# An LSTM step with four separate gates, 32-column recurrent products, and tanh results in PSUM

### Which function is being tuned?

```python
def step(carry, xw_t):                       # 1024 times, one after the other
    prev_h, prev_c = carry
    a = xw_t + prev_h @ Wh                   # [2, 256] @ [256, 1024]
    i, f, o = (jax.nn.sigmoid(a[:, k * 256:(k + 1) * 256]) for k in range(3))
    g = jnp.tanh(a[:, 768:])
    next_c = f * prev_c + i * g
    next_h = o * jnp.tanh(next_c)
    ...
x = x + hs                                   # hs: all next_h
x = x + mixture(x)                           # 2 shared experts, 8 routed, the best 2 of a token weighted
```

### Which lines change?

The gates get a PSUM bank each, and g and i a product, a scan and a tanh each (five tanhs and four gate scans a step, in place of four and three). The tanh results of f, i and c are written to PSUM, that of g to both of its places in SBUF by a repeated read; the sum of o goes to SBUF. Each recurrent product reads the same h columns again and again by a stride of zero, 16 times 2 or 8 times 4 columns, and writes 32 columns; all but the first copy lie in PSUM columns that nothing reads. The number of load and matmul pairs stays 32.

```diff
-        gates = bank("gates", 3)
-        state, up_sh, up_rt, acc_lg, xw_next = (...)
+        gates = bank("gates", 4)
+        up_sh, up_rt, acc_lg, xw_next = (...)
+        parts = [gates[:, q * BANK:q * BANK + HC * PARTS] for q in range(4)]
+        g_sum, i_sum, f_sum = (beside(q, HC * PARTS) for q in (G, I, F))
+        fac = beside(I, HC * 3, 288).rearrange("p (c j) -> p c j", j=3)
+        tf = beside(F, HC, 288)
+        cs = beside(O, HC * 3).rearrange("p (c j) -> p c j", j=3)
+        tc = beside(O, HC, 288)
...
             def lstm(s):                                    # ScalarE
-                activation(tf[:], f_sum..., ACT.Tanh, scale=0.5).then_inc(s_tanh, 1)
-                activation(gi_out, gi_sum..., ACT.Tanh, scale=0.5).then_inc(s_scan, 1)
+                activation(tf, last_of(f_sum), ACT.Tanh, scale=0.5).then_inc(s_tanh, 1)
+                activation(addend[:, :, 0:2], last_of(g_sum)....broadcast_to([P, HC, 2]), ACT.Tanh, scale=0.5).then_inc(s_scan, 1)
+                activation(fac[:, :, 1], last_of(i_sum), ACT.Tanh, scale=0.5).then_inc(s_scan, 1)
...
-                activation(tc[:], cs[:, :, 2], ACT.Tanh, scale=0.5).then_inc(s_tanh, 1)
+                activation(tc, cs[:, :, 2], ACT.Tanh, scale=0.5).then_inc(s_tanh, 1)
...
             def lstm(s):                                    # VectorE
-                summed(f_sum, f_ps, FG).then_inc(s_sum, 1)
-                summed(gi_sum, gi_ps, GI).then_inc(s_sum, 1)
+                summed(f_sum, F).then_inc(s_sum, 1)
+                summed(g_sum, G).then_inc(s_sum, 1)
+                summed(i_sum, I).then_inc(s_sum, 1)
...
-            def low(ps, m0, n):
-                for j in range(n):
+            def copies(q, m, n):
+                at = gates[:, q * BANK:q * BANK + n * APART].rearrange("p (r w) -> p r w", w=APART)
+                return at[:, :, m * B * PARTS:(m + 1) * B * PARTS].rearrange("p r (b j) -> p r b j", j=PARTS)
+            def again(at, n):
+                return at.rearrange("p b (r j) -> p r b j", r=1).broadcast_to([P, n, B, at.shape[2]])
+            def low(q):
+                n = WIDE // B                               # 16
+                for m in range(KC):
                     for c in range(KC):
-                        mm(columns(ps, j)[:, :, 0], wh_lo[...], hh[:, c, :, 1], ...)
+                        mm(copies(q, m, n)[:, :, :, 0:1], wh_lo[...], again(hh[:, c, :, 1:2], n), ...)
...
+            def high(q):                                    # as low, n = 8, columns 0:2, all of hh
...
             def lstm(s):                                    # TensorE
-                low(f_ps, 4, 2)
-                low(gi_ps, 0, 4)
+                low(F)
+                low(G)
+                low(I)
...
-                high(f_ps, 4, 2).then_inc(s_mul, 1)
-                high(gi_ps, 0, 4).then_inc(s_mul, 1)
+                high(F).then_inc(s_mul, 1)
+                high(G).then_inc(s_mul, 1)
+                high(I).then_inc(s_mul, 1)
```

More of the change, by code:

```diff
@@ L23 @@
 GATES = MC * B
-GI, FG, OG = 4 * B, 2 * B, 2 * B
+G, I, F, O = range(4)
 PARTS = 3
+WIDE = 32
+APART = 16
 LO = 2.0 ** 12
@@ L38 @@
 RC = HR // P
-F_OF, GI_OF, O_OF, C_OF = 1, 2, 3, 4
+F_OF, G_OF, I_OF, O_OF, C_OF = 1, 2, 3, 4, 5
 TF_OF, TO_OF, TC_OF = 1, 2, 3
@@ L89, in bank, with beside @@
             return ctx.enter_context(nc.psum_tensor(name, [P, n * BANK], F32))
-        gates = bank("gates", 3)
[L92 to L103, removed]
+        gates = bank("gates", 4)
+        up_sh, up_rt, acc_lg, xw_next = (bank(n) for n in ("up_sh", "up_rt", "acc_lg", "xw_next"))
+        parts = [gates[:, q * BANK:q * BANK + HC * PARTS] for q in range(4)]
+        gif_xw = gates.rearrange("p (q n) -> p q n", n=BANK)[:, G:O, 0:HC * PARTS].rearrange(
+            "p q (c j) -> p q c j", j=PARTS)[:, :, :, PARTS - 1]
+        o_xw = parts[O].rearrange("p (c j) -> p c j", j=PARTS)[:, :, PARTS - 1]
+        def beside(q, n, at=256):
+            return gates[:, q * BANK + at:q * BANK + at + n]
+        g_sum, i_sum, f_sum = (beside(q, HC * PARTS) for q in (G, I, F))
[3 more added lines that the diff above has]
+        tc = beside(O, HC, 288)
         xw_first = [xw_next[:, 0:TT], up_rt[:, 0:TT]]
@@ L147, in cond_resid_kernel @@
         largest = sb("largest", [P, MAX_OF])
-        first_banks = (up_sh, up_rt, xw_next, state)
+        first_banks = (up_sh, up_rt, xw_next, gates[:, O * BANK:(O + 1) * BANK])
         wh_times_lo = xw[:, TS * GATES:TS * GATES + KC * H4].rearrange("p (k n) -> p k n", k=KC)
@@ L151, in cond_resid_kernel @@
         hh = sb("hh", [P, KC, B, 2], F16)
+        h_lo, h_hi = hh[:, :, :, 0], hh[:, :, :, 1]
         h32 = sb("h32", [P, 2, HS, HC])
         seeds = sb("seeds", [P, 2, HS, GATES])
[L155 to L163, removed]
+        part_fac = sb("part_fac", [P, HC, PARTS])
+        o_sum = sb("o_sum", [P, HC * PARTS])
+        addend = sb("addend", [P, HC, 3])
         c_now = sb("c_now", [P, HC])
-        to = sb("to", [P, OG])
-        to1 = sb("to1", [P, OG])
+        to = sb("to", [P, HC])
+        to1 = sb("to1", [P, HC])
         tpart = sb("tpart", [P, NE])
@@ L196, in cond_resid_kernel @@
         s_hhi, s_hlo = sem("h_hi_ready"), sem("h_lo_ready")
-        s_mul, s_sum, s_tanh = sem("f_gi_o_multiplied"), sem("f_gi_o_c_summed"), sem("f_o_c_tanh")
+        s_mul, s_sum, s_tanh = sem("f_g_i_o_multiplied"), sem("f_g_i_o_c_summed"), sem("f_o_c_tanh")
         s_scan = sem("scan_operands_ready")
@@ L320, in _, with last_of @@
                 activation(dst_lo, src, ACT.Identity, scale=by_lo).then_inc(s_hi, 1)
+            def last_of(sums):
+                return sums.rearrange("p (c j) -> p c j", j=PARTS)[:, :, PARTS - 1]
             def lstm(s):
[L324 to L334, removed]
-                activation(tc[:], cs[:, :, 2], ACT.Tanh, scale=0.5).then_inc(s_tanh, 1)
+                act.wait_ge(s_sum, 5 * s + F_OF)
+                activation(tf, last_of(f_sum), ACT.Tanh, scale=0.5).then_inc(s_tanh, 1)
+                act.wait_ge(s_sum, 5 * s + G_OF)
+                activation(addend[:, :, 0:2], last_of(g_sum).rearrange("p (c o) -> p c o", o=1).broadcast_to([P, HC, 2]),
+                           ACT.Tanh, scale=0.5).then_inc(s_scan, 1)
+                act.wait_ge(s_sum, 5 * s + I_OF)
+                activation(fac[:, :, 1], last_of(i_sum), ACT.Tanh, scale=0.5).then_inc(s_scan, 1)
+                act.wait_ge(s_sum, 5 * s + O_OF)
+                activation(to[:], last_of(o_sum[:]), ACT.Tanh, scale=0.5).then_inc(s_tanh, 1)
+                act.wait_ge(s_sum, 5 * s + C_OF)
+                activation(tc, cs[:, :, 2], ACT.Tanh, scale=0.5).then_inc(s_tanh, 1)
             def first_tile(s):
@@ L371, in _ @@
                 first_tile(s)
-            take_back(act, s_sum, 4 * TS)
+            take_back(act, s_sum, 5 * TS)
             take_back(act, s_xwp, len(XW_FIRST))
@@ L389, in _, with of_gif, by_batch @@
             done = [0]
+            def of_gif(columns):
+                return columns.rearrange("p (q c) -> p q c", c=HC)
+            def by_batch(columns):
+                return columns.rearrange("p (k b) -> p k b", b=B)
             def link(ins):
@@ L409, in _ @@
             link(v.memset(part_fac[:, :, 1], 1.0 / LO))
-            link(v.memset(fac_add[:], 1.0))
+            link(v.memset(fac, 1.0))
             link(v.memset(fac[:, :, 0], 0.0))
@@ L431, in _ @@
             link(v.reciprocal(one_unit, unit))
-            link(v.tensor_copy(part_fac[:, :, 2], one_unit.broadcast_to([P, GI])))
+            link(v.tensor_copy(part_fac[:, :, 2], one_unit.broadcast_to([P, HC])))
             dve.wait_ge(s_xw0, 48)
@@ L455, in _ @@
             dve.wait_ge(s_xwc0, MC + 1)
-            v.tensor_copy(gif_xw, xw[:, 0:GI + FG])
-            v.tensor_copy(o_xw, xw[:, GI + FG:GATES]).then_inc(s_hhi, 1)
+            v.tensor_copy(gif_xw, of_gif(xw[:, 0:O * HC]))
+            v.tensor_copy(o_xw, xw[:, O * HC:GATES]).then_inc(s_hhi, 1)
             v.memset(hw0[:], 0.0).then_inc(s_hlo, 1)
@@ L558, in mixture, with summed @@
                     v.tensor_tensor(osb[:], acc.rearrange("p (k t) -> p k t", k=KC), xt[:], ALU.add).then_inc(s_fin, 1)
-            def summed(dst, ps, n):
-                return v.tensor_tensor_scan(dst, part_fac[:, 0:n, :].rearrange("p c j -> p (c j)"), ps, 0.0, ALU.mult, ALU.add)
+            def summed(dst, q):
+                return v.tensor_tensor_scan(dst, part_fac[:].rearrange("p c j -> p (c j)"), parts[q], 0.0, ALU.mult, ALU.add)
             def lstm(s):
                 piece, at = s // HS, s % HS
-                dve.wait_ge(s_mul, 3 * s + F_OF)
-                summed(f_sum, f_ps, FG).then_inc(s_sum, 1)
-                dve.wait_ge(s_mul, 3 * s + GI_OF)
-                summed(gi_sum, gi_ps, GI).then_inc(s_sum, 1)
+                dve.wait_ge(s_mul, 4 * s + F_OF)
+                summed(f_sum, F).then_inc(s_sum, 1)
+                dve.wait_ge(s_mul, 4 * s + G_OF)
```

(56 more changed lines are left out.)

### Where does the old version spend its time?

One profiled execution on the slowest core, in us unless ns is written; L12 is line 12 of the kernel. 1 busy time (PEld: TensorE's weight loads), 2 busy tenths in 40 slices (PEclk: granted clock), 3 DMA queues, 4 the chain that ended last, 5 costly groups with the idle time before them and its releaser, 6 DMA issues. The chain is left out here.

```text
span 2077.8 us, 93588 instructions
## 1 busy us (share of the span) xinstructions
PE 2032.3 (98%) x37356; PEld 1859.7 (90%) x37356; DVE 1725.4 (83%) x13239; ACT 862.3 (42%) x4505; POOL 135.8 (7%) x457
## 2 busy tenths in 40 slices
PE   8999999999999999999999999999999999999998
PEld 7889989899898989989899898998989899898998
DVE  7888888888888888888888888888888888888884
ACT  4554444444444434444444434444344343443432
POOL 0000000000000000000000000000000000000000
PEclk7555555555555555555555555555555555555557
DMA  5000000000000000000000000000000000000000
GB/s 226 3 3 3 3 6 3 6 3 3 5 3 5 3 3 5 3 5 3 5 3 3 6 3 6 3 3 5 3 5 3 5 3 3 5 3 5 3 3 7
DMA packets 7207, 19.72 MB, mean 9 GB/s; under 512 B 1136, under 2 KB 5616, under 8 KB 5872
## 3 DMA queue, kind: packets, MB, share of 16 engines
q1 hardware_dynamic: 6768, 13.73, 1.8%
HBM read 11.63 MB, written 2.10 MB: 7 GB/s over the span
## 5 line engine op out<-in xcount | busy, mean ns | idle before, releaser
L562 DVE TENSOR_TENSOR_SCAN gates<-part_fac,gates 128x12 f32<-128x12 f32 (+1 forms) x3072 | 591.4, 193 | 295.0 <-PE gates L672 247.6
L665 PEld LDWEIGHTS gates<-hh,wh_lo 128*128 128x128 f16 x16384 | 603.6, 105 | 198.5 <-DVE hh L590 168.9
L665 PE MATMUL gates<-hh,wh_lo 128*128 128x2 f16 x16384 | 748.2, 168 | 29.1 <-DVE hh L590 24.1
L672 PE MATMUL gates<-hh,wh_hi 128*128 128x4 f16 x16384 | 690.2, 167 | 3.6 <-DVE hh L603 3.6
L672 PEld LDWEIGHTS gates<-hh,wh_hi 128*128 128x128 f16 x16384 | 595.3, 104 | 4.9 <-DVE hh L603 4.9
L325 ACT ACTIVATE tf<-gates 128x4 f32<-128x4 f32 x1024 | 178.5, 174 | 873.0 <-DVE gates L562 873.0
L679 PE MATMUL up_rt<-xt,rw_sb 128*128 128x128 f32 x1024 | 297.1, 445 | 0.6 <-DVE hid_rt L529 0.5
L685 PE MATMUL acc_lg<-hid_rt,rw_sb 128*128 128x128 f32 x1024 | 296.8, 445 | 0.0
L679 PEld LDWEIGHTS up_rt<-xt,rw_sb 128*128 128x128 f32 x1024 | 230.9, 314 | 1.4 <-DVE hid_rt L529 1.4
L685 PEld LDWEIGHTS acc_lg<-hid_rt,rw_sb 128*128 128x128 f32 x1024 | 230.9, 314 | 0.2 <-DVE hid_rt L529 0.2
L332 ACT ACTIVATE to<-gates 128x4 f32<-128x4 f32 x1024 | 177.7, 174 | 87.2 <-DVE gates L562 6.7
(11 more groups left out here) (129 smaller groups left out, 1817.1 us busy)
## 6 DMA issues: line engine op xcount, KB each, us to landing
rw_sb<-rw SPq DMA_DIRECT2D x2, 2048.0 KB, 22.5
sw_sb<-sw SPq DMA_DIRECT2D x3, 1024.0 KB, 12.9
outT<-osb SPq DMA_DIRECT2D x16, 128.0 KB, 2.2
x_sb<-xT SPq DMA_DIRECT2D x1, 1920.0 KB, 9.4
wh_sb<-wh SPq DMA_DIRECT2D x1, 1024.0 KB, 4.8
wx_sb<-wx SPq DMA_DIRECT2D x1, 1024.0 KB, 7.1
x_sb<-xT SPq DMA_DIRECT2D x1, 128.0 KB, 5.8
eye_sb<-eye SPq DMA_DIRECT2D x1, 64.0 KB, 5.9
```

Source lines behind the costliest of these rows:

```text
L562: return v.tensor_tensor_scan(dst, part_fac[:, 0:n, :].rearrange("p c j -> p (c j)"), ps, 0.0, ALU.mult, ALU.add)
L665: mm(columns(ps, j)[:, :, 0], wh_lo[:, c, (m0 + j) * P:(m0 + j + 1) * P], hh[:, c, :, 1], start=(j == 0 and c == 0), stop=False, skip_grou ...
L672: last = mm(columns(ps, j)[:, :, 0:2], wh_hi[:, c, (m0 + j) * P:(m0 + j + 1) * P], hh[:, c, :, :], start=False, stop=True, skip_group_chec ...
```

### How fast was the old version?

| what | before |
|---|---|
| median of the runs | 2078.11 us |
| profiled execution: time, span | 2079.66 us, 2077.8 us |
| mean granted TensorE clock (1 is 2.4 GHz) | 0.513 |
| TensorE matmul busy, instructions | 2032.3 us (98%), 37356 |
| VectorE busy | 1725.4 us (83%) |
| ScalarE busy | 862.3 us (42%) |
| VectorE scans of the gates (three a step) | 591.4 us, 3072 of 193 ns |
| low products of the recurrence, 128x2 | 16384 of 168 ns |
| high products of the recurrence, 128x4 | 16384 of 167 ns |
| VectorE scans' wait for the high products | 247.6 us |
| low products' weight loads' wait for h | 168.9 us |

### Faster or slower?

Change in run time: -2.7%.

The changed kernel takes 2022.77 us (2021.93 to 2023.59), against 2078.43 us of the kernel before on the same chip: a ratio of 0.9731, 95% interval 0.9719 to 0.9743. That is 55.7 us less, or 0.054 us in each of 1024 steps. The profiled execution took 2023.38 us with a span of 2021.6 us, and its mean granted clock is 0.997 for 0.513 before.

A forecast was written before the change was run, and what follows sets the result against it. The prediction took the chain of one step, repeated 1024 times, as the bound. Clock, separate g and i, and tanh results in PSUM summed to about 0.10 us a step, some 100 us: 1980 us, range 1930 to 2050 us.

The forecast's parts named there:

- 32 columns should hide behind the weight load.: At TensorE's recurrent load and matmul pairs: limited by their issue, so widening each product to 32 columns costs nothing.
- The clock comes up, and gives 0.03 us a step and 0.02 more where TensorE holds a step up.: At TensorE's products: higher clock for most of the span, about 0.03 us a step, some 0.02 more where mixture work delays.
- g and i apart save 0.03 us a step.: At the gate scans: only a short scan and short tanh follow the last product, if instructions overlap; 0.03 us less.
- The rival, in which three scans run strictly one after another: At gate scans and tanhs: no overlap, some 0.13 us a step added, less 0.03 from clock; near 2180 us; slower 0.13.
- Tanh results in PSUM save 0.02 us a step.: At the tanhs of i and c: results written to PSUM may save a little, 0.02 us.
- If the clock stays low, near 2040 us.: Case for the whole kernel: without the higher clock only the scan and tanh savings remain, near 2040 us.

### Why was the prediction right in direction and too large in size?

The kernel became 55.7 us faster (2078.43 to 2022.77 us) because the chain of one step, repeated 1024 times, became shorter behind its products: the median step went from 1.95 to 1.90 us. With g and i apart and the tanh results in PSUM, but the products left at 2 and 4 columns and the clock at 0.513, the kernel already took 2032.47 us where the kernel before took 2081.4 us on the same chip: 48.9 us of the gain. The doubled clock adds little to it in this change, because the 32 columns that raise the clock lengthen the chain by about as much.

The parts, each from a run on its own. These runs were on a second chip, where the kernel before took 2081.4 us; the change itself is put there by its ratio:

| step by step | time | difference | median step |
|---|---|---|---|
| kernel before | 2081.4 us | | 1.95 us |
| with 32-column products | 2091.64 us | +10.2 us | 1.97 us |
| and g and i apart | 2062.34 us | -29.3 us | 1.94 us |
| and tanh results in PSUM (the change: 0.9731 x 2081.4) | 2025.4 us | -36.9 us | 1.90 us |

The parts are not free of each other. With the products at 2 and 4 columns the last two together gave 48.9 us and not 66.2 us: the median step falls by 0.06 us there (1.95 to 1.89 us) and not by 0.07 us, and 12 steps in each of 15 tiles, in which TensorE is late at 1.2 GHz, stay at 2.00 us.

- "32 columns should hide behind the weight load." This is the step that failed, a cost put at nothing: 12 low load and matmul pairs took 0.34 us at 2.4 GHz with 32 columns and 0.31 us with 16, and at 1.2 GHz 0.59 us for 0.32 us. With 16 columns and all else as in the change the kernel took 1981.23 us, a median step of 1.86 us. By the ratios to the kernel before, columns 17 to 32 cost (0.9731 - 0.9519) x 2081.4 = 44 us, as much as the forecast of 1980 us missed by. The Trainium skill, "TensorE: Matmul & The Clock Gate", section "Back-to-back issue gap", gives a matmul by itself one cycle for each moving column at 1.2 GHz, 26.7 ns for 32 columns by an estimate from the page, and says that in a stream of load and matmul pairs both set the distance. By the first alone 32 columns would just fit into the 26.7 ns that a pair with 16 columns took here; the measured 49 ns go with the second.
- "The clock comes up, and gives 0.03 us a step and 0.02 more where TensorE holds a step up." The clock came up (0.513 to 0.997). The price was read from the very first step of the kernel before, which began at 2.4 GHz with 2 and 4 columns; what was added was the clock together with 32 columns, and so the price did not come. With the wide products alone the kernel took 2091.64 us for 2081.4 us: from the first load to the first gate scan 0.67 us in place of 0.63 us. Only the steps that TensorE held up won, about 12 in each of 15 tiles, from 2.00 us to the median. Without the cost of columns 17 to 32 the price is right: from the change with 2 and 4 columns to the change with 16, the time falls from 2032.47 to 1981.23 us, 0.050 us a step, and within the kernel with 16 columns the median step is 1.90 us at 1.2 GHz and 1.86 us at 2.4 GHz.
- "g and i apart save 0.03 us a step." Right beside 32-column products: 29.3 us, 0.029 us a step. The rival, in which three scans run strictly one after another, did not come: three took 0.39 us, two had taken 0.43 us, because successive scans overlap in time: one alone is 186 ns long.
- "Tanh results in PSUM save 0.02 us a step." The mechanism was right, the size too small: 36.9 us, or 0.036 us a step. Each tanh took 158 ns for 173 to 176 ns, two of them on the chain, and the rest lies in VectorE's instructions that read them (the product for h 161 ns for 166 ns). The Trainium skill, "ScalarE: Activation LUTs", section "Step-by-step: what each stage is for", says that ScalarE reaches PSUM with less latency than SBUF; the trace agrees with 158 against 173 to 176 ns. As the two savings of this part and the one before come to 0.048 us a step with the products at 2 and 4 columns, their sum of 0.05 us was well sized.
- "If the clock stays low, near 2040 us." Close: without wide products the change took 2032.47 us at a clock of 0.513, and its median step, 1.89 us, is even below that of the whole change. By the prediction's own terms (0.05 us in 1024 steps) the figure should have been 2027 us. What the wide products take off beside the separate gates is (0.9763 - 0.9731) x 2081.4, some 7 us. By steps it is about 10 us: 12 steps in 15 tiles are shorter by some 0.11 us each (20 us), and each of 1024 is longer by 0.01 us (10 us).

### What carries over to other kernels?

A higher granted clock is worth only what the critical chain spends at TensorE's rate: here TensorE's wait for h grew from 168.9 to 541.2 us over the span, while the chain's own first part became longer. When work is added to raise the clock, price it on the chain too, and try the least of it that still raises the clock: with 16 columns the raised clock was worth some 50 us, with 32 columns 44 us of that were lost again. In a chain of tiny instructions, look at each result's place and at how many operands a wait covers: some 15 ns in each of two instructions, a thousand times over, was the largest part of this gain.

### What did the runs show of the hardware that was not expected?

- The mean granted clock was 0.513 with 2 and 4 moving columns, 0.958 with 16 and 0.997 with 32, all beside the same mixture work.
- A ScalarE tanh of 128x4 from PSUM took 158 ns to PSUM and 174 ns to SBUF; from SBUF to SBUF, for the sum of o, 207 ns. That one is off the chain, since the tanh of c ends later.
- With 32 columns instead of 16 the 12 low load and matmul pairs at 1.2 GHz took 0.59 us instead of 0.32 us, while 16 cost no more than 2. Up to 16 columns the doubled clock hardly shortened them (0.31 us).
